# Flamingo block with gated expert layer on one core: routing three batches early, expert weights staged in later experts' places, and constant products added on TensorE

## The diff under test

- Constant products: `keep_clock` issues products of constants into a free bank, each of 128x512,, at several places of each round (10 and 32 products in the last one) and ahead of the first `up` (32).
- The routing of batches 0 to 2 (12 of 16 row groups) runs in the last round; behind the last router only the last four row groups go through the picks. The slot one-hots now carry the row number, so the table is the product of `row_slot` and `in_tile`, and `row_entry` is gone. The slots are filled by one instruction for each row group and pick, with a constant fp16 row as input, not by two broadcast comparisons.
- Expert weights: the pieces of experts 1, 3, 4, 5 and 6 are staged in the places of later experts (one piece of expert 5 keeps the shared place), and the loads of experts 1 to 6 are issued at other points; the two halves are split in another order and at other places. In round 1 VectorE no longer splits expert 0, and the two weight maxima there move ahead of the statistics of the next batch.
- The loop's edge lies behind `up` of the next tile instead of behind `turn_h`. The probability table's products come behind the second `up`.

```diff
-SPLITS = (0, 1, 2, 3, 4, 5, 7, 6)
-HIGH_AFTER = {1: (7, 0), 2: (7, 1), 3: (6, 0), 4: (6, 1)}
-LOW_AFTER = {0: (5, 0), 1: (5, 1), 2: (7, 0), 3: (7, 1), 4: (6, 0), 5: (6, 1)}
-GAP_STEP = 6 * TOPK
+LOW_ORDER = [(0, 0), (2, 0), (0, 1), (1, 0), (1, 1), (2, 1)] + [(e, n) for e in range(3, E) for n in range(2)]
+HIGH_AFTER = {2: [(4, 0), (4, 1)], 3: [(5, 0), (5, 1)], 4: [(6, 0)], 5: [(6, 1), (7, 0)], 6: [(7, 1)]}
+LOW_AFTER = {1: [(3, 0), (3, 1)], 2: [(4, 0)], 3: [(4, 1), (5, 0)], 4: [(5, 1), (6, 0)], 5: [(6, 1), (7, 0)], 6: [(7, 1)]}
+FIRST = (B - 1) * T
+TOP_STEPS = 6 * TOPK
+SLOT_STEPS = 2 * TOPK + 3
+GAP_STEP = 3 + 2 * TOP_STEPS + SLOT_STEPS
...
-        own_stage = {3: [w_lo[:, 4, :].bitcast(F32), w_hi[:, 5, :].bitcast(F32)],
-                     4: [w_hi[:, 7, :].bitcast(F32), w_lo[:, 7, :].bitcast(F32)],
-                     6: [w_stage6[0][:, :], w_stage6[1][:, :]],
-                     7: [w_hi[:, 6, :].bitcast(F32), w_lo[:, 6, :].bitcast(F32)]}
-        SHARED = [e for e in SPLITS if e not in own_stage]
+        own_stage = {1: [w_lo[:, 3, :].bitcast(F32), w_lo[:, 4, :].bitcast(F32)],
+                     3: [w_hi[:, 4, :].bitcast(F32), w_hi[:, 5, :].bitcast(F32)],
+                     4: [w_lo[:, 5, :].bitcast(F32), w_hi[:, 6, :].bitcast(F32)],
+                     5: [w_stage[0][:, :], w_lo[:, 6, :].bitcast(F32)],
+                     6: [w_hi[:, 7, :].bitcast(F32), w_lo[:, 7, :].bitcast(F32)],
+                     7: [w_stage7[0][:, :], w_stage7[1][:, :]]}
 
         def stage_of(e):
 
             return own_stage[e] if e in own_stage else [w_stage[0][:, :], w_stage[1][:, :]]
 
...
+        HIGH_FREE = {4: (3, 0), 5: (3, 1), 6: (4, 1), 7: (6, 0)}
+        LOW_FREE = {3: (1, 0), 4: (1, 1), 5: (4, 0), 6: (5, 1), 7: (6, 1)}
+
+        def load_w(eng, e, pieces=range(2)):
+            free = []
+            if e == 2:
+                free = [(0, 0), (0, 1)]
+            elif e == 3:
+                eng.wait_ge(s["as_rows"], T // 2 * B)
+                eng.wait_ge(s["wq_turn"], KD * B)
+                eng.wait_ge(s["aw_s"], B)
+            elif e == 4:
+                eng.wait_ge(s["cq_turn"], KI * B)
+                eng.wait_ge(s["ac_s"], B)
                 eng.wait_ge(s["a_s"], T * B)
-            elif e == 4:
+            elif e == 5:
+                eng.wait_ge(s["xn2_out_s"], 16 * B)
+                eng.wait_ge(s["xn2_turn"], T * B)
+                free = [(2, 0), None]
+            elif e == 6:
                 eng.wait_ge(s["x_out_s"], 16 * B)
                 eng.wait_ge(s["router"], B)
-            elif e == 7:
-                eng.wait_ge(s["xn2_out_s"], 16 * B)
-                if e in SHARED[1:]:
-                    eng.wait_ge(s["wlo_s"], split_no(SHARED[SHARED.index(e) - 1], n))
-                eng.dma_start(stage_of(e)[n], wexp[e, :, lo:hi]).then_inc((wl_own[e] if e in wl_own else wl)[n], 16)
+            for n in pieces:
+                lo, hi = PIECES[n]
+                if free and free[n]:
+                    eng.wait_ge(s["wlo_s"], low_no(*free[n]))
+                eng.dma_start(stage_of(e)[n], wexp[e, :, lo:hi]).then_inc(s[f"w{e}_{n}"], 16)
 
...
-                    load_w(sp, 6)
+                    load_w(sp, 7)
             load_c(B - 1)
+            load_w(sp, 2, [0])
             load_residual(B - 1)
 
             wait(sp, "zero_s", 1)
             sp.dma_start(rows[TRASH:TRASH + P, :], zeros).then_inc(s["init_s"], 16)
 
+            load_w(sp, 2, [1])
             load_w(sp, 3)
-            load_w(sp, 2)
+            load_w(sp, 4)
 
             wait(sp, "xn2_s", T * B)
             sp.dma_start(xn2_rows[(B - 1) * S:B * S, :].rearrange("(t p) d -> p t d", p=P), xn2).then_inc(s["xn2_out_s"], 16)
-            load_w(sp, 5)
-            load_w(sp, 4)
+            load_w(sp, 6)
...
+            def route_slots(lo, hi, prefix):
+
+                for k in range(TOPK):
+                    step(v.tensor_tensor(tmp_e[:, lo:hi, :], ohs[:, lo:hi, k, :],
+                                         prefix[:, :].rearrange("p (i e) -> p i e", e=E), ALU.mult))
+                    step(v.tensor_reduce(pos[:, lo:hi, k], tmp_e[:, lo:hi, :], X, ALU.add))
+                step(v.tensor_scalar(tile_x[:, lo:hi, :], pos[:, lo:hi, :], 1.0 / P, -0.5 + 1.0 / 512, ALU.mult, ALU.add))
+                step(v.tensor_scalar(tile_x[:, lo:hi, :], tile_x[:, lo:hi, :], ROUND, ROUND, ALU.add, ALU.subtract))
+                step(v.scalar_tensor_tensor(out=slot_of[:, lo:hi, :], in0=tile_x[:, lo:hi, :], scalar=-float(P),
+                                            in1=pos[:, lo:hi, :], op0=ALU.mult, op1=ALU.add))
+
+            def fill_slots(lo, hi):
+
+                for i in range(lo, hi):
+                    for k in range(TOPK):
+                        last = v.tensor_scalar(row_slot[:, i * TOPK + k, :], iota_h[:, :], slot_of[:, i, k:k + 1],
+                                               row_id[:, i:i + 1], ALU.is_equal, ALU.mult)
+                return last
+
...
+            def route_first_rows():
+
+                wait(v, "r_shift_s", B)
+                v.wait_ge(s["prefix"], 1)
+                route_slots(0, FIRST, pA[1][:, 0:FIRST * E])
+                v.wait_ge(s["init_s"], 16)
+                fill_slots(0, FIRST).then_inc(s["slots_s"], 1)
+
+            v.wait_ge(s["consts_a"], N_CONST)
+            v.tensor_copy(iota_h[:, :], iota_p).then_inc(s["iota_s"], 1)
             for r in range(B + 2):
+                if r == B + 1:
+                    split_low(0, 1)
...
+                if r == 1:
+                    second_weight_max(0)
+                    first_weight_max(1)
+                if r == B:
+                    split_low(0, 0)
+                if r == B + 1:
+                    v.wait_ge(s["score_s"], B - 1)
+                    route_top(0, FIRST)
...
-                if r == 1:
-                    split_low(0)
-                if r == B + 1:
-                    split_low(1)
...
+                if r == B:
+                    split_low(2, 0)
...
+                    route_first_rows()
                 second_scores(r - 2)
+                if r == B:
+                    route_constants()
...
+            route_top(FIRST, NTOK)
             assert n_rt[0] == GAP_STEP
-
-            v.wait_ge(s["prefix"], 1)
-            step(v.tensor_scalar(n_tiles[:, :], pH[0][:, NTOK * E:(NTOK + 1) * E], 1.0 / P,
+            v.wait_ge(s["prefix"], 2)
+            step(v.tensor_scalar(n_tiles[:, :], pH[0][:, (NTOK - FIRST) * E:(NTOK - FIRST + 1) * E], 1.0 / P,
                                  (P - 1.0) / P - 0.5 + 1.0 / 512, ALU.mult, ALU.add))
             step(v.tensor_scalar(n_tiles[:, :], n_tiles[:, :], ROUND, ROUND, ALU.add, ALU.subtract))
             step(v.tensor_scalar(n_tiles[:, :], n_tiles[:, :], 1.0, None, ALU.max))
             step(v.tensor_tensor_scan(n_ends[:, :], ones_e[:, :], n_tiles[:, :], 0.0, ALU.mult, ALU.add))
             step(v.tensor_tensor(n_starts[:, :], n_ends[:, :], n_tiles[:, :], ALU.subtract))
-
...
+            route_slots(FIRST, NTOK, pH[0][:, 0:(NTOK - FIRST) * E])
+
+            step(v.tensor_tensor(tmp_e[:, :, :], ohs[:, :, :, :].rearrange("p i k e -> p (i k) e"),
+                                 over_rows(n_starts[:, :], J), ALU.mult))
+            step(v.tensor_reduce(start_of, tmp_e[:, :, :], X, ALU.add))
+            step(v.tensor_tensor(tile_of[:, :, :].rearrange("p i k -> p (i k)"), start_of,
+                                 tile_x[:, :, :].rearrange("p i k -> p (i k)"), ALU.add))
             iota_tb = iota_t[:, :].rearrange("p (a t) -> p a t", a=1).to_broadcast([P, J, NT])
-            step(v.tensor_tensor(in_tile, iota_tb, tile_b, ALU.is_equal))
-            row_b = row_no.rearrange("p k i -> p (k i)").rearrange("p (j a) -> p j a", a=1).to_broadcast([P, J, NT])
-            v.tensor_tensor(row_entry, in_tile, row_b, ALU.mult)
-            iota_pb = iota_p[:, :].rearrange("p (a m) -> p a m", a=1).to_broadcast([P, NTOK, P])
-            v.wait_ge(s["init_s"], 16)
-            for k in range(TOPK):
-                slot_b = slot_of[:, k, :].rearrange("p (j a) -> p j a", a=1).to_broadcast([P, NTOK, P])
-                v.tensor_tensor(in_slot[:, k * NTOK:(k + 1) * NTOK, :], iota_pb, slot_b, ALU.is_equal
-                                ).then_inc(s["table_free"], 1)
+            v.tensor_tensor(in_tile, iota_tb, over_j(tile_of[:, :, :], J, NT), ALU.is_equal).then_inc(s["in_tile_s"], 1)
+            fill_slots(FIRST, NTOK).then_inc(s["late_slots_s"], 1)
...
+            split_low(1, 0)
+            split_low(1, 1)
...
-            split_low_piece(3, 0)
-            low_x(0, 0)
-            split_low_piece(3, 1)
-            for t in range(1, XG):
+                if isinstance(t, int):
+                    for e, n in LOW_AFTER.get(t, []):
+                        split_low(e, n)
+
+            for t in range(XG):
                 low_x(t, t)
+            split_low(2, 1)
+            tile(0, 0)
...
+                    split_high(2, 1)
```

(180 more changed lines are left out.)

121 lines of the change are left out of this document (40 added, 81 removed).

## The computation

```python
def _smooth_quant_linear(x, w):
    s = jnp.sqrt(jnp.maximum(amax_x, EPS) / jnp.maximum(amax_w, EPS))   # amax over rows, per column
    xs = x / s;  ws = w * s
    x_scale = jnp.maximum(jnp.max(jnp.abs(xs), axis=-1, keepdims=True), EPS) / QMAX
    w_scale = jnp.maximum(jnp.max(jnp.abs(ws), axis=-1, keepdims=True), EPS) / QMAX
    x_q = jnp.clip(jnp.round(xs / x_scale), -QMAX, QMAX)
    w_q = jnp.clip(jnp.round(ws / w_scale), -QMAX, QMAX)
    return x_q @ w_q.T * x_scale * w_scale.T
# block 1, per batch: gate, up = split(linear(layernorm(x), w)); a = silu(gate) * up
#                     x = x + tanh(g_xattn) * linear(a, c)
# block 2: x = x + tanh(g_ffn) * experts(layernorm(x))
scores = jnp.einsum('btd,ed->bte', x, Wg)                 # 4 x 512 rows, 8 experts
topk_s, topk_i = jax.lax.top_k(scores, 2)
probs = jax.nn.softmax(topk_s, axis=-1)
for e in range(E):
    h = silu(x @ W1[e].T) * (x @ W2[e].T)                 # 512 -> 352
    y = y + w[..., e:e + 1] * (h @ W3[e].T)               # 352 -> 512
```

## Baseline

| | before |
|---|---|
| median of 3 runs | 484.75 us (482.78 to 486.15) |
| profiled execution, time and span | 483.79 us, 482.0 us |
| busy: TensorE, VectorE, ScalarE, GpSimd | 365.1, 257.2, 227.1, 185.0 us |
| granted TensorE clock, 20 to 40 us | 0.61 |
| granted TensorE clock, 180 to 200 us | 0.56 |
| granted TensorE clock, 200 to 230 us | 0.50 |
| granted TensorE clock, 230 to 270 us | 0.99 to 1.00 |
| TensorE busy, 200 to 220 us | 2.65 us |
| scores of the last batch complete on VectorE | 197.2 us |
| row indices of the gathers complete on VectorE | 215.2 us |
| first expert product starts | 224.9 us |
| products of one expert tile once the loop is steady | 3.58 `up` + 1.94 `down` + 0.33 `turn_h` us |

### One profiled run, no edit

The page is one execution under the profiler, slowest core; times in us unless marked ns, Lnnn a source line. Parts: engine busy times, 40 slices in busy tenths (PEclk is TensorE's granted clock), DMA queues, the critical chain, the costliest instruction groups (busy, mean ns, idle before and its releaser), DMA issues.

```text
span 482.0 us, 7683 instructions
## 1 busy us (share of the span) xinstructions
PE 365.1 (76%) x2197; PEld 245.4 (51%) x2206; DVE 257.2 (53%) x483; ACT 227.1 (47%) x378; POOL 185.0 (38%) x200
## 2 busy tenths in 40 slices
PE   0634586958859655413998699999999999999992
PEld 0532474944845534401564365555655655655660
DVE  4569888898875585498766332222222322322210
ACT  1285397497498777415356233333333333333221
POOL 2320345255265232017055444444444444444222
PEclk9759779799798875555999899999999999999998
DMA  7764546864512955947766668777778777778733
GB/s 263 308 269 152 208 176 211 344 241 148 203 44 88 347 220 193 376 161 143 83 87 128 109 110 136 130 128 131 130 126 135 125 130 133 126 129 132 116 45 44
DMA packets 60646, 78.42 MB, mean 163 GB/s; under 512 B 43665, under 2 KB 43665, under 8 KB 56657
## 3 DMA queue, kind: packets, MB, share of 16 engines
q1 hardware_dynamic: 47904, 48.13, 35.1%
q0 software_dynamic: 8736, 20.45, 25.2%
q10 hardware_dynamic: 3984, 9.57, 5.2%
HBM read 49.04 MB, written 18.87 MB: 141 GB/s over the span
## 4 chain that ended last, share of the span: by engine, by line
PE 51%; DVE 17%; ACT 8%; issue 7%; DMA 7%; POOL 7%; SPq 0%; POOLq 0%; ACTq 0%; DVEq 0%
PE pH L1367 27%; PE pY L1384 14%; POOL w_hi L429 3%; DVE w_lo L505 3%; DMA w_stage<-wexp 2%; PE pB L1375 2%; ACT w_lo L1043 2%; DMA xn<-xn_rows,turn_ix 2%; PE pY L1298 2%; PE pB L1161 2%; DVE x_st L518 1%; POOL w_lo L421 1%; DMA x_in<-x_t 1%; ACT xn L926 1%; DVE ws_max L587 1%
## 5 line engine op out<-in xcount | busy, mean ns | idle before, releaser
L1367 PE MATMUL pH<-w_hi,a 128*128 x416 | 100.9, 322 | 17.6 <-DMA a<-first_space 10.7
L1384 PE MATMUL pY<-w_hi,first_space 128*128 x234 | 76.0, 379 | 2.8 <-DVE first_space L858 2.8
L853 DVE SCALAR_TENSOR_TENSOR first_space<-pH,first_space 128x352 f32<-128x352 f32 x39 | 20.4, 524 | 99.9 <-ACT first_space L1111 99.9
L1111 ACT ACTIVATE first_space<-pH 128x352 f32<-128x352 f32 x39 | 18.1, 464 | 111.7 <-PE pH L1367 108.0
L1367 PE MATMUL pH<-w_lo,a 128*128 x208 | 66.9, 322 | 0.0
L464 POOL DMA_INDIRECT rows<-x_in,turn_ix x33 | 56.7, 1718 | 18.3 <-issue 18.3
L1367 PEld LDWEIGHTS pH<-w_hi,a 128*128 128x128 f16 x416 | 41.7, 100 | 42.5 <-issue 21.1
L858 DVE TENSOR_TENSOR first_space<-pB,first_space 128x384 f16<-128x384 f32 x39 | 21.8, 558 | 52.8 <-ACT first_space L1115 52.8
L1367 PE MATMUL pH<-w_hi,xn 128*128 x208 | 48.7, 313 | 0.3 <-issue 0.3
L1121 ACT ACTIVATE x_in<-pY,y_tmp 128x512 f32<-128x512 f32 x39 | 26.8, 687 | 40.4 <-PE pY L1384 40.2
L1384 PE MATMUL pY<-w_lo,first_space 128*128 x117 | 44.3, 379 | 0.0
(11 more groups left out here) (205 smaller groups left out, 729.2 us busy)
## 6 DMA issues: line engine op xcount, KB each, us to landing
w_stage<-wexp SPq DMA_DIRECT2D x10, 1088.0 KB, 8.2
w_hi<-w_turned SPq DMA_DIRECT2D x4, 1024.0 KB, 6.0
w_hi<-w_t SPq DMA_DIRECT2D x4, 1024.0 KB, 5.7
w_hi<-x_t SPq DMA_DIRECT2D x4, 1024.0 KB, 8.4
rows<-w_hi ACTq DMA_DIRECT2D x4, 1024.0 KB, 5.7
x_in<-x_t SPq DMA_DIRECT2D x3, 1024.0 KB, 7.6
xn_rows<-w_lo ACTq DMA_DIRECT2D x3, 1024.0 KB, 12.7
w_lo<-wexp SPq DMA_DIRECT2D x2, 1088.0 KB, 8.2
```

The costliest lines, as they stand in the source:

```text
L853: v.scalar_tensor_tensor(out=h[:, 0:H], in0=pH[1][:, 0:H], scalar=1.0 / WSCALE, in1=gate_s[:, :], op0=ALU.mult, op1=ALU.mult).then_inc(s[" ...
L1111: act.activation(gate_s[:, :], pH[0][:, 0:H], ACT.Silu, scale=1.0 / WSCALE).then_inc(s["gate_s_s"], 1)
L1367: last = pe.matmul(pH[part][:, 0:H], xT[j][:, half + k, :], weights(ws, e, lo, lo + H), start=(k == 0 and m == 0), stop=(k == KD - 1 and m ...
L1384: last = pe.matmul(pY[0][:, :], hs[:, k, :], weights(ws, e, lo, lo + D), start=(k == 0 and m == 0), stop=(k == KH - 1 and m == 2))
```

## Expected

It took chains through all engines to bound the first 215 us and TensorE the loop from about 270 us. Savings of 7 + 1 + 6 + 6 + 13 = 33 us from 484.75 gave 452 us, range 439 to 466.

## Timing with the edit

Run time went up by 1.3%.

| | before | after |
|---|---|---|
| median | 484.94 us (482.78 to 486.15, 4 runs) | 490.46 us (489.62 to 493.02, 4 runs) |
| ratio after to before | | 1.0128 (95% interval 1.0074 to 1.0181) |
| span of the profiled execution | 482.0 us | 487.8 us |

The kernel became slower by about 1.3%, not faster. In a second comparison the unchanged kernel after took 489.2 us against 484.38 us before, ratio 1.0118 (1.004 to 1.0195). Of the four runs of the kernel with the splits one tile earlier only one, of 470.6 us, was undisturbed by a slower state of the core, so no ratio is given for it.

What follows compares the result with a forecast made beforehand.

Steps and rivals of the forecast that it cites:

- the loop's start: First tiles of the loop: of some 23 us of waits and slow clock, 10 us stay and 13 us are saved.
- The gains ahead of the loop: Everything up to the row indices: savings of 7, 1 and 6 us up to the scores, then 6 us in routing.
- The way named for a slower end: Waits for expert 3's load, constant products ahead of work, paired splits stalling as before: 490 us; chance of slower 0.03.
- The first batch: Start of the kernel: the gate follows its product at about 40.5 us, rows up to 2.7 us earlier; some 7 us saved.
- The middle rounds: Rounds after the first batch: they gain and lose a little, since splits return elsewhere; 1 us saved.
- The last round: Router product of 6.64 us halves, nearby transposes too, if constant products stay inside waits; about 6 us saved.
- Routing: Last scores to indices: row entries vanish, slot comparisons shrink, picks are smaller, start steps return; net 6 us saved.
- the steady tile: Loop from about 270 us: TensorE bounds it at 5.85 us a tile, which the change leaves alone.

## Looking back

### Why the prediction was wrong

It forecast 452 us, 33 us faster; the kernel took 490.5 us, 5.5 us more than before. The step that failed and turned the sign is the loop's start: 13 us were to be saved there, and the first eight tiles took 23.3 us longer (81.9 us instead of 58.6). The gains ahead of the loop, 19 us measured against 20 forecast, came, but not in the shares that the prediction gave them.

**Main cause.** Four `up` products, of tiles 4 to 7, wait for a low split that VectorE runs only behind the vector work of the tile before. The change puts the last low piece of experts 4, 5, 6 and 7 behind tiles 3, 4, 5 and 6, and `up(t)` waits for all pieces of experts up to t. So `up(4)` cannot start until tile 3's h is done and a 2.42 us split has followed; ahead of tiles 6 and 7 a high split of 1.91 us on ScalarE stands in the same line. The four waits came to 18.7 us. In the kernel before, the trace shows one such wait, of 4.0 us ahead of tile 6. From the first `up` to that of tile 8 the kernel after took 81.9 us, before 58.6 us. With the wait reduced to the experts that those tiles really use, and every split where it was, it took 59.1 us and the kernel 475.8 us, 1.9% faster than before; with the waits kept and the splits one tile earlier, 59.5 us. The amount of splitting is therefore not the cause. The order is.

**The price of a wait was taken as the wait alone.** Behind each gap `up` ran 5.43 to 6.67 us instead of 3.75; the granted clock was 0.77 between 240 and 292 us, beside 1.00 in the kernel with the reduced wait from 242 to 273 us. With constant products in the four gaps, `up` took 3.7 us each and 9.6 us of the 22.8 (81.9 less 59.1) came back while the waits stayed (7.8 us against a second profile of the kernel after). The idle gaps there were about 4 and 5.4 us long. The Trainium skill describes this form of loss, waits (there for data) that drop the clock so that the next group starts slow, in "TensorE: Matmul & The Clock Gate", section "HAM oscillation — how this bites in real kernels"; the trace agrees, with products of up to 501 ns behind the gaps, where the clock was at 1.2 GHz, beside 312 ns at 2.4 GHz.

**The step on the loop's start.** The prediction said that of 23 us of waits and slow clock at the loop's start 13 would go, as earlier loads free the queues and splits move into the gathers' wait, and 10 would stay for paired splits. Two things were wrong with it. First the size: the 23 us came from multiplying 39 tiles by 5.85 us, but that was the shortest distance, not the mean. The loop before repeated 5.9, 5.9 and 6.3 us, on average 6.05; only 58.6 - 8 x 5.85 = 11.8 us were lost up to tile 8, so there were never 13 to save. Second the direction: it added up VectorE's work behind a tile (two pieces of 4.8 us against a tile of 5.85) and never asked which piece each `up` waits for. The lists in the diff answer that without any time: in the change the last piece of expert t is split behind tile t - 1. The way named for a slower end, waiting for expert 3's load, constant products in front of work and paired splits, gave 490 us by number, which is luck, and not by mechanism: the stall was the one piece that `up` waited for, not the pair. Where a pair did stand in the chain, 4.75 us ahead of tile 3, the distance was 7.1 us instead of 5.9.

**First batch and rounds (forecast 7 + 1 + 6 = 14 us).** Right in the sum, as the last batch's scores came 13.0 us earlier; the parts did not hold. The first batch gave 9.1 us instead of 7. Its first gate came at 37.9 us instead of 45.1, and with every constant product taken out its scores still came 7.1 us earlier: that part is the moved splits and maxima. The granted clock between 20 and 40 us was 1.00 with and without constant products, and 0.61 before. The middle rounds gave 1.2 us, as forecast. The last round gave 2.7 us instead of 6. The forecast rested on a router product of half its 6.64 us; it took 3.78 us in the profile after, but in four of the five other profiles with the same constant products it took 5.3 to 6.64 us, at a granted clock of 0.50 to 0.63, and the last round then took 32.4 to 33.9 us where it had taken 33.3 us before. So this term held in part and by luck of the execution. In all six profiles with these constant products the scores came between 184.2 and 190.5 us, without them in one profile at 191.1 us. In whole kernels the constant products were worth 8.5 us (498.9 to 490.5); how that splits between rounds one profile each does not settle.

**Routing (forecast 6 us).** Right: from scores to indices 18.0 us became 12.0, with the slots at 1.78 us instead of 4.40 and the row entries of 1.46 us gone.

**Left out: the way from indices to the first `up`, +4.6 us.** The prediction counted the splits that move into the gathers' wait as free. Beside VectorE's splits GpSimd's first gather took 3.11 us to issue, and 1.21 us with those splits moved behind the rows' halves; that kernel took 484.05 us against 489.2 of the unchanged one in the same comparison. Each of the slow issues ended 0.8 to 1.1 us after the end of the split piece that ran beside it. The Trainium skill's "SBUF — State Buffer", section "Who interferes with whom", says that a VectorE instruction with two inputs in SBUF contends with a GpSimd instruction that reads SBUF, and the trace agrees: the split reads `w_lo` and `w_hi`, and the gather takes its row numbers from `y_tmp`. The same section infers that the generation of a GpSimd transfer's descriptors is not held up by a `tensor_tensor`; here the issue of the gather as a whole, 3.11 us beside a split and 1.21 us without, was held up, and the measurement decides. Which part of the issue waits, the reading of row numbers or the descriptors, no run separates.

**Left out: the loop's edge, -3.1 us.** The prediction left the steady tile alone. With the edge behind `up` instead of ahead of it, three tiles took 5.86 + 6.00 + 5.93 us instead of 5.89 + 5.95 + 6.31. That the edge is the reason is argued from its place (the long distance comes once per turn); it was not run alone.

### What to carry to other kernels

When work is spread behind the steps of a pipeline, write down for each consumer which piece it waits for and behind which step that piece runs; a piece placed in the last step before its consumer makes the two serial, however small it is. Count a TensorE gap with the slow products that follow it, which here were up to four tenths of the loss. Filling a wait with constant products is not the same as securing the clock behind it: look at the product that it is meant for in more than one profile. And a start that is no longer held by one thing is held by the next: with the gaps gone, the chain passed to the scatter-adds, the first of them about 7 us each, and the rest of the loop took 4.7 and 7.4 us longer in the two kernels without gaps than in the kernel after.

### What the runs showed of the hardware that was not expected

A VectorE split of 2.4 us (fp32 and fp16 inputs in SBUF) stretched the issue of an indirect gather on GpSimd from 0.95 to 1.2 us to 1.8 to 3.1 us; in the kernel before, one of 2.51 us beside a split shows the same. Two gaps of 4 us in TensorE's work were followed by an `up` of 5.43 and 6.67 us instead of 3.75, two of 5.4 us by 6.34 and 6.17 us: a longer gap did not make the next `up` slower. In a second profile of the same kernel the first of these gaps, 3.95 us, was followed by an `up` of 3.75 us. Likewise the router's product of the last batch, behind the same 32 constant products of 7.07 us, ran at a granted clock of 0.90 or more in two profiles and of 0.50 to 0.63 in four.
